# One attention step per scan chunk, with an earlier softplus and joined LayerNorms, in a two-layer transformer and Mamba kernel

### What is the reference?

```python
x = x + attn(layernorm(x))        # 16 heads of 8, rotary positions, causal
x = x + ffn0(layernorm(x))        # has a residual inside:
    # x = x + attention(layernorm(x)); x = x + moe(layernorm(x))    8 experts, top 2, GELU
x = x + mamba_block(layernorm(x)) # layer norm inside again, residual inside:
    # u, z = W_in xn; u = silu(conv4(u)); B, C, dt_in = W_x u
    # dt = softplus(W_dt dt_in + dt_bias)
    # h = exp(dt*A) * h + dt*B*u    over 256 steps, 256 channels x 16 states
    # y = sum(h*C) + u*D;  out = W_out (y * silu(z))
x = x + moe1(layernorm(x))        # 16 experts, top 4, clipped gated activation
```

### What was edited?

Five things move. The sixteen steps of the first attention are spread one to a chunk over chunks 0 to 9 (six stand before the loop), the output projection goes to chunk 10, and the next q, k, v to chunk 13. Rows are spread a chunk earlier. The softplus takes its absolute value on ScalarE and its maximum with zero on VectorE straight from PSUM, stands before the row copies in ScalarE's list, and `start_y` stands before the rows in TensorE's. The two layer norms that follow each other are joined: the second one's variance is worked out from the first one's, so one pass of statistics and one power serve both.

```diff
-SCORES_AT = [[6, 7], [8, 9], [10, 11], [12, 13], [14, 15]] + [[]] * (2 * NCH - 5)
-OUT_AT, NEXT_AT = 5, 10
+SCORES_AT = [[n] for n in range(6, H)] + [[]] * (2 * NCH - 10)
+OUT_AT, NEXT_AT = 10, 13
-ROWS = 4
+ROWS_FIRST = [(0, k) for k in range(4)] + [(1, 0), (1, 1)]
+ROWS_AT = [[(g + 1 + d, k) for k in ((0, 1) if d else (2, 3)) if g + 1 + d < NCH] for g in range(NCH) for d in range(ND)]
...
# TensorE
-                for g in (4, 5):
-                    front(max_pass, 0, 1, g)
+                front(max_pass, 0, 1, 4)
+                front(max_pass, 0, 1, 5)
+                back(start_y)
                 back(spread_row, 0, 0)
                 back(spread_row, 0, 1)
                 front(max_turn, 0, 1)
                 back(spread_row, 0, 2)
-                front(attend, 0, 0, 0)
                 back(spread_row, 0, 3)
-                back(start_y)
-                for g in range(1, 6):
+                for g in range(6):
                     front(attend, 0, 0, g)
+                    if 1 <= g <= 2:
+                        back(spread_row, 1, g - 1)
 
                 for c, (g, d) in enumerate(chunks):
-                    if g + 1 < NCH:
-                        back(spread_row, g + 1, 2 * d)
+                    for row in ROWS_AT[c][:1]:
+                        back(spread_row, *row)
                     for n in SCORES_AT[c]:
                         front(attend, 0, n // (H // 2), n % (H // 2))
-                    if g + 1 < NCH:
-                        back(spread_row, g + 1, 2 * d + 1)
+                    for row in ROWS_AT[c][1:]:
+                        back(spread_row, *row)
...
# VectorE
+            def statistics_twice(it, steps, src, stats, mv, ve, var):
...
+                steps.note(V.tensor_scalar(ve[:, 0, :], mv[:, :, 1], EPS, None, ALU.add))
+                dve.wait_ge(*steps.now(it))
+                steps.note(V.reciprocal(ve[:, 1, :], ve[:, 0, :]))
+                dve.wait_ge(*steps.now(it))
+                steps.note(V.tensor_tensor(ve[:, 1, :], ve[:, 1, :], mv[:, :, 1], ALU.mult))
+                dve.wait_ge(*steps.now(it))
+                V.tensor_scalar(ve[:, 1, :], ve[:, 1, :], EPS, None, ALU.add).then_inc(var.sem, 1)
+
+            def apply_twice(it, k, steps, src, once, twice, mv, rstd, rstd_s, norm):
+
+                dve.wait_ge(*rstd_s.at(it, k + 1))
+                steps.note(V.tensor_tensor(rstd[:, 1, :], rstd[:, 1, :], rstd[:, 0, :], ALU.mult))
+                dve.wait_ge(*steps.now(it))
+                for n, dst in ((1, twice), (0, once)):
+                    for t in range(NT):
+                        last = V.tensor_scalar(dst[:, t, :], src[:, t, :], mv[:, t, 0:1], rstd[:, n, t:t + 1],
+                                               ALU.subtract, ALU.mult)
+                    last.then_inc(norm.sem, 1)
...
+            def softplus_x(it):
+
+                dve.wait_ge(*bc.filled(it, "dt"))
+                for d in range(ND):
+                    dve.wait_ge(*spa_ready.at(it, d + 1))
+                    last = V.tensor_scalar(sp_x[:, d * T:(d + 1) * T], bc.buf("dt")[:, d * T:(d + 1) * T],
+                                           dt_bias[:, d:d + 1], 0.0, ALU.add, ALU.max)
+                last.then_inc(bc.sem_free("dt"), 1)
...
-                back(stats_b, 0, x2)
+                back(statistics_twice, dve_b, x2, st_b, mv_b, ve_b, var_b)
                 front(maximum, 0, 0, 2)
-                back(apply_b, 0, x2, xl)
-                if b is not None:
-                    dve.wait_ge(*norm_b.at(b, 1))
-                back(stats_b, 1, xl)
+                back(apply_twice, 0, dve_b, x2, xl, nb, mv_b, rstd_b, rstd_s_b, norm_b)
                 front(maximum, 0, 0, 3)
-                back(apply_b, 1, xl, nb)
...
                 back(split_bc)
+                back(softplus_x)
                 front(maximum, 0, 1, 4)
                 front(maximum, 0, 1, 5)
                 back(softplus_w)
-                front(second_part, 0, 1)
                 back(softplus)
                 back(dt_u)
-
                 back(dt_b_u, 0)
+                front(second_part, 0, 1)
+
...
                         front(residual, x1, ("proj", 0), x1)
-                        front(stats_a, 1, x1)
+                        front(statistics_twice, dve_a, x1, st_a, mv_a, ve_a, var_a)
                     if c == OUT_AT + 2:
-                        front(apply_a, 1, x1, xa)
-                        if a is not None:
-                            dve.wait_ge(*norm_a.at(a, 2))
-                        front(stats_a, 2, xa)
-                    if c == OUT_AT + 3:
-                        front(apply_a, 2, xa, xn)
+                        front(apply_twice, 1, dve_a, x1, xa, xn, mv_a, rstd_a, rstd_s_a, norm_a)
...
# ScalarE
-                    last = A(sp_x[:, d * T:(d + 1) * T], bc.buf("dt")[:, d * T:(d + 1) * T], ACT.Identity,
-                             bias=dt_bias[:, d:d + 1])
-                last.then_inc(bc.sem_free("dt"), 1)
-                act.wait_ge(*bc.released(it, "dt"))
-                act_steps.note(A(sp_e, sp_x, ACT.Abs))
-                act.wait_ge(*act_steps.now(it))
+                    A(sp_e[:, d * T:(d + 1) * T], bc.buf("dt")[:, d * T:(d + 1) * T], ACT.Abs,
+                      bias=dt_bias[:, d:d + 1]).then_inc(spa_ready.sem, 1)
+                act.wait_ge(*spa_ready.at(it, ND))
                 A(sp_e, sp_e, ACT.Exp, scale=-1.0).then_inc(spe_ready.sem, 1)
...
                 back(split_bc)
+                back(softplus_exp)
+                back(softplus_ln)
                 back(row_copy, 0, 0)
                 back(row_copy, 0, 1)
-                back(softplus_exp)
+                back(decays, 0, 0)
                 front(first_part, 0, 1)
-                front(exponent, 0, 0, 0)
-                back(softplus_ln)
                 back(row_copy, 0, 2)
                 back(row_copy, 0, 3)
+                back(decays, 0, 1)
+                front(exponent, 0, 0, 0)
                 front(exponent, 0, 0, 1)
-                back(decays, 0, 0)
+                back(row_copy, 1, 0)
                 front(exponent, 0, 0, 2)
-                back(decays, 0, 1)
+                back(row_copy, 1, 1)
```

More of the change, by code:

```diff
@@ L146 @@
 ]
-STEPS_DVE_A, STEPS_DVE_B, STEPS_ACT = 16, 40, 2
+STEPS_DVE_A, STEPS_DVE_B, STEPS_ACT = 18, 42, 1
 PARTS_AT = {0: ((0, 1), (3, 4), (2,)), 1: ((1,), (2,), (0, 3))}
@@ L222, in build_program @@
         pick = sb("pick", [NPART * 2 * NS, 2 * NS], BF16)
-        minus_half = sb("minus_half", [P, NT])
+        minus_half = sb("minus_half", [P, 2, NT])
         xin, xn, xnT = sb("xin", [P, NT, C]), sb("xn", [P, NT, C]), sb("xnT", [P, T])
@@ L238, in build_program @@
         st_a, mv_a = sb("st_a", [P, NT, 6]), sb("mv_a", [P, NT, 2])
-        ve_a, rstd_a = sb("ve_a", [P, NT]), sb("rstd_a", [P, NT])
+        ve_a, rstd_a = sb("ve_a", [P, 2, NT]), sb("rstd_a", [P, 2, NT])
         x2_yn = sb("x2_yn", [P, 2, T])
@@ L261, in build_program @@
         st_b, mv_b = sb("st_b", [P, NT, 6]), sb("mv_b", [P, NT, 2])
-        ve_b, rstd_b = sb("ve_b", [P, NT]), sb("rstd_b", [P, NT])
+        ve_b, rstd_b = sb("ve_b", [P, 2, NT]), sb("rstd_b", [P, 2, NT])
         zs = upad[:, :, NC - 1:NC - 1 + S]
@@ L304, in build_program @@
         bb = ring("bb", [ps_bb[:, :]],
-                  ["xfT", "router0"] + [("down0", e) for e in range(E0)] + ["ynT", "dbc"] + [("row", g, k) for g in range(NCH) for k in range(ROWS)]
+                  ["xfT", "router0"] + [("down0", e) for e in range(E0)] + ["ynT", "dbc"] + [("row", g, k) for g, k in ROWS_FIRST + [row for rows in ROWS_AT for row in rows]]
                   + ["out", "yhT", "router1", "gT", "bias"] + [("down1", e) for e in range(E1)])
@@ L323, in build_program @@
         x_loaded = signal("x_loaded", 16)
-        var_a, rstd_s_a, norm_a = signal("var_a", 4), signal("rstd_s_a", 4), signal("norm_a", 4)
-        var_b, rstd_s_b, norm_b = signal("var_b", 3), signal("rstd_s_b", 3), signal("norm_b", 3)
+        var_a, rstd_s_a, norm_a = signal("var_a", 3), signal("rstd_s_a", 3), signal("norm_a", 4)
+        var_b, rstd_s_b, norm_b = signal("var_b", 2), signal("rstd_s_b", 2), signal("norm_b", 3)
         qk_ready = signal("qk_ready", 2)
@@ L341, in build_program @@
         b1_ready, b2_ready, b2c_ready, b3_ready = (signal(n, 1) for n in ("b1_ready", "b2_ready", "b2c_ready", "b3_ready"))
-        spe_ready, spw_ready, spl_ready = signal("spe_ready", 1), signal("spw_ready", 1), signal("spl_ready", 1)
+        spa_ready, spe_ready, spw_ready, spl_ready = (signal(n, ND if n == "spa_ready" else 1) for n in
+                                                  ("spa_ready", "spe_ready", "spw_ready", "spl_ready"))
         dt_ready, dtu_ready = signal("dt_ready", 1), signal("dtu_ready", 1)
@@ L475, in x_turn @@
             def x_turn(it, a):
-                pe.wait_ge(*norm_a.at(it, 1 if a == 0 else 3))
+                pe.wait_ge(*norm_a.at(it, 1 if a == 0 else 2))
```

(66 more changed lines are left out.)

### What did one profiled run look like?

One profiled execution on the slowest core, in us unless ns is written; L12 is line 12 of the kernel. 1 busy time (PEld: TensorE's weight loads), 2 busy tenths in 40 slices (PEclk: granted clock), 3 DMA queues, 4 the chain that ended last, 5 costly groups with the idle time before them and its releaser, 6 DMA issues.

```text
span 5357.9 us, 67772 instructions
## 1 busy us (share of the span) xinstructions
PE 3859.4 (72%) x23040; PEld 2533.9 (47%) x23040; DVE 3446.6 (64%) x6145; ACT 2102.8 (39%) x3731; POOL 625.7 (12%) x484
## 2 busy tenths in 40 slices
PE   3577768686677777768676777767777777686766
PEld 2444536354363544536445364543635445364533
DVE  2357576665757657576575756657576575766757
ACT  1243344433345343344433444333353433444343
POOL 0001102011020100102011020100201011020111
PEclk7688888887888878888887887877888888888878
DMA  3111111011111111110111110111110111101100
GB/s 84 28 29 28 29 29 25 9 28 32 27 30 17 16 30 28 30 29 12 22 28 32 27 30 3 28 32 27 30 22 12 30 28 30 29 16 16 28 3 3
DMA packets 82081, 135.90 MB, mean 25 GB/s; under 512 B 14202, under 2 KB 75794, under 8 KB 76946
## 3 DMA queue, kind: packets, MB, share of 16 engines
q1 hardware_dynamic: 81684, 130.87, 15.4%
HBM read 87.83 MB, written 42.99 MB: 24 GB/s over the span
## 4 chain that ended last, share of the span: by engine, by line
PE 36%; issue 36%; DVE 15%; ACT 7%; POOL 3%; DMA 2%; SPq 1%; DVEq 0%; ACTq 0%; POOLq 0%
PE ps_bb L749 5%; DVE sb_hst L1099 4%; PE ps_am L568 4%; PE ps_sc L518 3%; PE ps_bc L725 2%; PE ps_sc L516 2%; PE ps_bc L726 2%; PE ps_bc L727 2%; PE ps_sc L543 2%; ACT sb_tmp L1382 2%; PE ps_am L570 1%; POOL sb_parts L1620 1%; PE ps_sc L541 1%; PE ps_bc L695 1%; ACT sb_brow L1473 1%
## 5 line engine op out<-in xcount | busy, mean ns | idle before, releaser
L703 PE MATMUL ps_bc<-sb_hst,sb_ident 128*128 128x512 f32 x1024 | 618.2, 735 | 257.8 <-DVE sb_hst L1108 256.9
L940 DVE TENSOR_REDUCE sb_mx<-ps_sc 128x4 f32<-128x1024 f32 (+1 forms) x384 | 463.2, 1222 | 479.3 <-PE ps_sc L518 474.9
L516 PE MATMUL ps_sc<-sb_mask_qk,sb_identb 128*128 128x128 bf16 x2048 | 451.4, 274 | 400.1 <-DMA sb_ks<-part_scratch 298.9
L1099 DVE TENSOR_TENSOR_SCAN sb_hst<-sb_da,sb_dbu 128x1024 f32<-128x1024 f32 x256 | 598.9, 2339 | 0.0
L1382 ACT ACTIVATE sb_tmp<-ps_sc 128x768 f32<-128x768 f32 x512 | 410.7, 810 | 363.4 <-PE ps_sc L549 358.2
L516 PEld LDWEIGHTS ps_sc<-sb_mask_qk,sb_identb 128*128 128x128 bf16 x2048 | 257.2, 127 | 483.5 <-DMA sb_ks<-part_scratch 233.7
L1630 POOL TENSOR_TENSOR sb_nb_acc<-sb_nb_acc,sb_brow 128x512 f32<-128x512 f32 x256 | 335.4, 1310 | 1202.6 <-ACT sb_brow L1517 1202.6
L518 PE MATMUL ps_sc<-sb_ks,sb_qs 72*128 72x256 bf16 (+1 forms) x2048 | 473.0, 319 | 0.0
L703 PEld LDWEIGHTS ps_bc<-sb_hst,sb_ident 128*128 128x128 f32 x1024 | 212.2, 224 | 493.8 <-DVE sb_hst L1108 329.8
L1125 DVE TENSOR_TENSOR sb_dbu<-sb_brow,sb_u 128x1024 f32<-128x1024 f32 x256 | 314.2, 1232 | 202.2 <-ACT sb_brow L1473 200.4
L679 PE MATMUL ps_bb<-sb_bcp,sb_pick 96*128 96x512 bf16 x512 | 228.6, 447 | 232.8 <-ACT sb_x_yn L1473 135.0
(11 more groups left out here) (206 smaller groups left out, 7708.5 us busy)
## 6 DMA issues: line engine op xcount, KB each, us to landing
part_scratch<-sb_parts SPq DMA_DIRECT2D x288, 128.0 KB, 2.4
sb_qs<-part_scratch SPq DMA_DIRECT2D x128, 256.0 KB
sb_ks<-part_scratch SPq DMA_DIRECT2D x128, 256.0 KB
sb_xin<-in_x SPq DMA_DIRECT2D x16, 256.0 KB, 2.9
sb_qs<-part_scratch SPq DMA_DIRECT2D x32, 128.0 KB
sb_ks<-part_scratch SPq DMA_DIRECT2D x32, 128.0 KB
out_y<-sb_nb_acc SPq DMA_DIRECT2D x16, 256.0 KB, 2.4
sb_da<-in_w SPq DMA_DIRECT2D x1, 1024.0 KB
```

What stands on the lines that cost most here:

```text
L516: mm(dst[:, (j + 1) * n - P:(j + 1) * n], identb[:, :], mask_qk[:, :], start=True, stop=False, skip_group_check=True)
L703: last = mm(bc.buf("y")[:, d * T:(d + 1) * T], ident[:, :], hsr.buf(use)[:, j * T:(j + 1) * T], start=False, stop=(g == NCH - 1 and j == 1))
L940: V.tensor_reduce(mx[:, 2 * s + qt, h0:h0 + 2 * T // n], sc.buf(use).rearrange("p (h k) -> p h k", k=n), AX.X, ALU.max, negate=True).then_ ...
L1099: V.tensor_tensor_scan(hsr.buf(use), dar.buf(use), dbr.buf(use), 0.0, ALU.mult, ALU.add)\
```

### What were the times without the change?

| | |
|---|---|
| median of 3 runs | 5369.25 us (5358.85 to 5374.32) |
| profiled execution | 5359.75 us, span 5357.9 us |
| TensorE matmul busy | 3859.4 us (72%) |
| VectorE busy | 3446.6 us (64%) |
| ScalarE busy | 2102.8 us (39%) |
| GpSimd busy | 625.7 us (12%) |
| granted TensorE clock, mean | 0.823 |
| HBM traffic | 24 GB/s over the span |

### What was expected?

VectorE paces the scan stretch, which the transfer of split q and k ends, so only an earlier split gains. Fifteen pairs at 1 us and some 5 us in the last give 20 us: 5350 us, range 5290 to 5405.

### Faster or slower?

New time over old: 1.0041, so close to no change.

| | before | after |
|---|---|---|
| median of 6 runs each | 5371.78 us (5358.85 to 5386.78) | 5392.39 us (5390.91 to 5396.95) |
| profiled execution, span | 5357.9 us | 5395.2 us |
| granted TensorE clock, mean | 0.823 | 0.806 |
| VectorE busy | 3446.6 us | 3435.3 us |

The ratio is 1.0041, with a 95% interval of 1.0023 to 1.0058: slower by 0.4%. The number of busy microseconds hardly moved; what moved are the waits. The two profiled executions differ by 37.3 us of span, the medians by 20.6 us, because the one of before took 5359.75 us, 12.0 under its median, and the one of after 5396.95 us, 4.6 above. This is who VectorE waited for, in the kernel before: instruction, releaser, then us in total, times and the longest.

What follows compares the result with a forecast made beforehand.

Steps and rivals of the forecast that it cites:

- The frame of the forecast: Scan stretch: the q, k split's transfer ends it; moving next q, k three chunks later eats nearly all even pacing gives.
- the sum up to that split: Scan stretch: q, k rests after the fourteenth chunk near 2697 against 2698.5 before, about 1.5 us a pair left.
- The first scan: Start of the scan stretch: put 7 us earlier, through early softplus and start_y no longer delaying the dt*u product.
- The product of dt and u: Ahead of the first scan: start_y no longer delays this product by 3.30 us.
- The third scan: Early scans: only about 5 us earlier, near 2636, as TensorE does seven attention steps before the first sum of y.
- Ten chunks from the third to the thirteenth scan: Ten chunks at 4.60 us, three normalisations at 0.55 us, joined statistics at 3 us: thirteenth scan near 2687.
- From the thirteenth scan to the rest of q: End of the scan stretch: scan near 2687, normalised xn near 2692, q, k rests after the fourteenth chunk near 2697.
- The way named for a slower result: TensorE and ScalarE hold chunks at 5.0 us: 4 us a pair, about 5410 us; slower by over 0.3%, chance 0.26.
- The joined norm in the back part: Back part's joined LayerNorm: pushes one maximum behind eight applications and costs about 0.5 us.
- The last pair: Last pair of sequences, where no attention stands in the way: some 5 us gained.
- the way behind the first maximum: From the next attention's first maximum to the next pair's statistics: the prediction gave no term for a change there.

### Why was the prediction wrong?

A gain of 20 us was forecast from 5369, and the kernel became 21 us slower. The range held the time, the direction was wrong.

**The main cause is the attention schedule, by which the next q and k are projected at chunk 13 of 16 instead of chunk 10.** VectorE forms the rests of q and k, they are split in bf16 parts and go through DRAM, and the maximum passes of the next attention wait for them, and behind these the projection of y and the whole second mixture. With the attention schedule alone put back (two steps per chunk, output projection at 5, next q, k at 10) the kernel took 5263.4 us, 2.0% less than the one before; with that schedule alone added to the kernel before it took 5494.5 us, 2.2% more. The early softplus, the rows a chunk ahead and the joined norms gain about 107 us together (5370.4 - 5263.4), and the schedule costs about 129 us (5392.4 - 5263.4), more than that gain.

What the runs show is the cost of the schedule as a whole, for the even steps, the late output projection and the late q, k were moved together. The traces show how it acts: with the schedule put back a pair is 8.2 us shorter than after the change in the mean of the fifteen pairs, and 6.6 us of that stand ahead of the rest of next q (116.77 us after the pair's layer-norm statistics instead of 123.41). The other 1.8 us stand behind the first maximum.

**The frame of the forecast was right.** It said that a transfer ends the scan stretch, not the last scan, that the gain is only what brings the split of q and k forward, and that moving q, k three chunks later eats nearly all that even pacing gives. The last scan came 13 us earlier, which was worth nothing in these pairs: VectorE's idle time ahead of the first maximum rose from 7.28 to 22.76 us. The distance from the rest of q to that maximum stayed, 34.2 and 34.4 us. What the frame left out is that the way behind that maximum would not stay as long as it was (see below).

**The step that failed is the sum up to that split, above all a wait that it put at nothing.** It gave 1.5 us earlier in each pair; measured were 2.3 us later in the pair it was worked out for, an error of 3.8 us. The largest part is a wait of 1.79 us for the output projection. Its terms, counted from the layer norm's statistics of the pair:

- The first scan was put 7 us earlier and came 5.4 us earlier. The product of dt and u, without its wait of 3.30 us, brought 3.3 us as forecast. dt itself came 3.1 us earlier, and would have come 3.6 us earlier but for 0.56 us of the joined norm, which the forecast had counted by itself. Of these 6.9 us another 0.9 us go to a piece of the front half that now stands between the two products ahead of the scan: a subtraction of 0.41 us and a wait of 0.48 us for a copy on ScalarE. That copy stands behind the first decay in ScalarE's list, and the decay waits for dt, then for the load of a table. ScalarE's timeline after the change, then VectorE's with dt, that piece and its wait:

```profile
2638.33 1.28 ACT L1514 ACT_TABLE_LOAD   x1 [1.22 <-DVE sb_dt L1133]
2639.62 1.33 ACT L1514 ACTIVATE sb_da<-sb_dt,sb_decay 128x510 f32<-128x510 f32 x2
```

```profile
2637.01 1.23 DVE L1133 TENSOR_TENSOR sb_dt<-sb_dbu,sb_hst 128x1024 f32<-128x1024 f32 x1
...
2641.32 0.41 DVE L982 TENSOR_TENSOR sb_parts<-ps_sc,sb_parts 16x256 bf16<-16x256 f32 x1 [0.48 <-ACT sb_parts L1410]
```

- The third scan was put at 58.7 us and came at 60.6. Nearly all of this was passed on from the first: from the first to the third 17.6 us were forecast and 17.9 taken. That the number came out so near is luck. The reason given was that TensorE has seven attention steps ahead of the first sum of y, for which the third scan waits; what held VectorE was something that the forecast had missed. VectorE works its list in order: the first normalisation stood behind the first scan, and VectorE waited 8.07 us there for TensorE's first attention steps, with the second scan behind it, although that scan's own input was ready. With that normalisation moved behind the second scan the way from the first to the third was 15.4 us, and the kernel took 5345.1 us instead of 5392.4. This one line of order costs more than the whole difference to the kernel before. The line is the same in the kernel before, where VectorE waited only 1.37 us there.
- Ten chunks from the third to the thirteenth scan were put at 50.7 us and took 52.5. The pace itself held: scans follow each other 4.60 to 4.69 us apart with one attention step in each chunk, and about 5.2 where a normalisation stands between them. The 1.8 us are a wait for the output projection ahead of the residual sum, 1.79 us, which the sum had left out.
- From the thirteenth scan to the rest of q 10.0 us were forecast and 10.4 taken.

**The way named for a slower result did not happen.** It was that the chunks would be held up at 5.0 us; they kept 4.60 to 4.69. The time ended on that side through single waits and small pieces of work at the two ends of the stretch. Since each microsecond ahead of chunk 13 is paid fifteen times, an expected gain of 1.5 us was smaller than what the sum had left out.

**The smaller terms.** The joined norm in the back part was put at 0.5 us a pair; from the statistics to the convolution it is 13.52 us before and 14.08 after, so it costs 0.56; that is already in the time of the first scan as counted here. The last pair was put 5 us shorter and is 9.3 us shorter; its last scan comes 12.5 us earlier, and there no attention waits for q and k.

**A term that the forecast put at nothing is the way behind the first maximum.** From there to the next pair's statistics this pair takes 1.0 us more (168.74 us before, 169.75 after), and the mean pair 1.8 us more (166.83 and 168.62). The granted clock there is lower, 0.58 instead of 0.62 in the first 8 us and 0.65 instead of 0.70 in the 30 us behind. These are the stretches of before (7.4 us long the first), with the columns length, PE, PEld, DVE, ACT, POOL, granted clock, DMA share, GB/s:

```profile
2732.70:2740.10 7.40, 7.36 (x56) 6.12 (x54) 6.62 (x6) 0.00 (x0) 0.00 (x0) 0.62 0.00 1
2740.10:2770.10 30.00, 20.30 (x129) 16.41 (x127) 21.35 (x61) 3.19 (x7) 1.01 (x1) 0.70 0.01 2
```

Then those of after:

```profile
2758.00:2765.90 7.90, 7.86 (x56) 6.59 (x54) 6.62 (x6) 0.00 (x0) 0.00 (x0) 0.58 0.00 0
2765.90:2795.90 30.00, 20.30 (x125) 16.73 (x123) 20.75 (x59) 3.20 (x7) 1.01 (x1) 0.65 0.01 2
```

TensorE stood idle for 3.86 us ahead of the first pass before, and for 18.24 us after. These are the first two matmuls of one kind in the pass, before and then after:

```profile
2731.31 0.23 PE L516 MATMUL ps_sc<-sb_mask_qk,sb_identb 128*128 128x128 bf16 x1 [3.86 <-DMA sb_ks<-part_scratch]
...
2731.49 0.31 PE L516 MATMUL ps_sc<-sb_mask_qk,sb_identb 128*128 128x128 bf16 x1
```

```profile
2756.49 0.29 PE L518 MATMUL ps_sc<-sb_mask_qk,sb_identb 128*128 128x128 bf16 x1 [18.24 <-DMA sb_ks<-part_scratch]
...
2756.79 0.31 PE L518 MATMUL ps_sc<-sb_mask_qk,sb_identb 128*128 128x128 bf16 x1
```

So in the kernel before, too, the pass was slow from the second of these matmuls on. That the longer idle time lowers the clock behind it is argued, not shown: with ten more matmuls in the gap, and with eighteen, which left only 2.62 us of it, these stretches stayed at 0.57 to 0.59 and 0.65 to 0.66, and the kernel took 5392.8 and 5419.7 us. Part of the difference may lie in the executions compared: the profiled one of before took 12.0 us less than its median and that of after 4.6 us more, together 1.1 us for each of the fifteen pairs. But with the attention schedule put back the way behind the first maximum was 166.86 us in the mean, as in the kernel before, though that profiled execution was 10 us over its median. How much of the 1.8 us belongs to the schedule, and by what mechanism, stays open. The Trainium skill ("TensorE: Matmul & The Clock Gate", section "HAM oscillation — how this bites in real kernels") says that a burst of matmuls behind a long enough wait for DMA starts at the lower clock. At its first pass the trace agrees: behind 18.24 us of idle time matmuls of the pass carry 0.31 us, behind 2.62 us they carry 0.22 us. But with the fast start the lower clock came back within the same passes, and what it gained up to the first maximum, 0.6 us a pair, was lost behind it.

### What carries over to other kernels?

In a pipeline of in-order engines, ask of each moved step what transfer it starts. A step that starts a 34 us trip through DRAM belongs as early as its inputs allow, and work with slack, such as the last scans, belongs behind it; here even pacing of the engines cost more than it gave, because it put that step later. When the forecast gain is one or two microseconds a round, go through the list of the busiest engine instruction by instruction and ask of each wait what stands behind it: one misplaced wait of 8 us cost here more than the change was to bring. And when a change has several parts, measure the largest one both alone and left out: here it showed a gain of 2% hidden under a loss of 2.4%, both of the time before.

### What did the runs show of the hardware?

Extra matmuls in a gap that was idle anyway were not always free. With ten the time was unchanged; with eighteen, which ended before the wait did, the kernel was slower by 27 us than without, and single pairs took up to 333.9 us instead of 327.7. In a slow pair (331.1 us) a stretch of 20 us, more than 100 us behind the extra work, has a granted clock of 0.50, where the same stretch of a pair in the run with ten has 0.55, and that of a pair of 327.9 us in the run with eighteen 0.63. Where the loss comes from was not tried. This is that stretch of the slow pair, in the same columns as the stretches above:

```profile
3878.60:3898.60 20.00, 10.93 (x34) 7.78 (x33) 9.14 (x47) 5.43 (x10) 4.02 (x4) 0.50 0.07 17
```

A change of ScalarE's table shows as a load of 1.28 us with no other gap: after the change the work before the load ends at 2630.56 and the load begins at 2630.58. The Trainium skill ("ScalarE: Activation LUTs", section "What ACT_TABLE_LOAD costs") gives about 1283 ns for the load, which agrees, and about 1380 ns for a drain beside it, which does not show here: the measurement decides.

```profile
2629.88 0.68 ACT L1483 ACTIVATE sb_dbu<-ps_bc,sb_dt_bias 128x512 f32<-128x512 f32 x1
2630.58 1.28 ACT L1486 ACT_TABLE_LOAD   x1
2631.87 1.06 ACT L1486 ACTIVATE sb_dbu<-sb_dbu 128x1024 f32<-128x1024 f32 x1
```
